# Scores in blocks of 64 rows, attention products in two crossed phases, exponentials of two banks in one instruction

## The chip, the cores and the metric

The kernel runs on one core of a Trainium2 chip. The metric is the device time of one execution in microseconds (us); smaller is better. The core has five engines that each run their own instruction list in order and wait for each other on semaphores: TensorE (PE in the profile, its weight loads PEld), VectorE (DVE), ScalarE (ACT), GpSimd (POOL) and SyncE (SP, which here only issues DMAs).

## What is computed

Sixteen images of 3x256x256 are turned to grey, filtered with two 3x3 Scharr kernels, and the absolute values of the two results are added and halved; with 128 text rows this gives 384 rows of 256 features for each image. Then follow a layer norm, sliding-window causal attention (16 heads of 16 features, window 64, a linear position term), a residual, a second layer norm, and a mixture of 8 experts (two for each row) with one shared expert.

```python
h = abs(conv(gray, scharr)).sum(axis=1) / 2
h = concatenate([h, txt], axis=1)                     # 16 x 384 x 256
xn = layernorm(h)
q, k, v = split_heads(xn @ qkv_w.T + qkv_b)           # 16 heads of 16
a = softmax(q @ k.T / 4 + slope * (m - n), where 0 <= n - m < 64)
h = h + (a @ v) @ proj_w.T + proj_b
h = h + moe(layernorm(h))                             # top 2 of 8, and a shared expert
```

## The kernel before, in words

Three stages follow each other: A, the 16 images one after the other up to the routing of each row; B, 56 tiles of 256 rows through their experts; C, the shared expert and the sum. The change is in A alone. Matrices that need more than f16 are held as a high and a low f16 half, and a product is three matmuls (high by high, high by low, low by high).

In A an image is worked in four quads of four heads; quad q holds the heads of channel chunk q // 2 (each chunk is 8 heads, 16 partitions each), and `parity` zeroes the heads that the quad leaves out. T is 3 tiles of P = 128 rows, N is 384. PSUM banks 0 to 3 hold the scores of the quad's four heads, banks 4 and 5 the sums over values and over ones, banks 6 and 7 (FB, FB + 1) everything else in turn. One quad goes through these steps:

- `smax` (PE): a mask with the position term is written to the four banks (`mask_a`, by an identity), then q by k of each tile of 128 rows against its 192 keys is added; 12 products of 32 rows by 128 columns.
- `row_max` (DVE): the largest score of each row, four reductions over two banks each, 512 columns for each bank.
- `max_turn`, `masks`, `score` (PE): the maxima are turned, and the scores are computed a second time, with keys on the partitions: a mask, then k_h by q_h, k_l by q_h, and a third product of `k_a` with `aug_r`, in which `aug_r` carries the low half of q and the negative maximum. Three heads do their first two products before `aug_r` is there, the fourth after it. 36 products for a quad.
- `augment` (DVE): makes `aug_r` from the turned maxima.
- `softmax_exp` (ACT): the exponential of each bank as it gets ready, four instructions.
- `attend` (PE): exponentials by values into bank 4 and by ones into bank 5, f32, four heads on four column groups; 24 products that run as 48 instructions.

Between these steps each engine's order, written out by hand in its `body`, holds the image's other work: for image i also the front of image i + 1 (`conv`, `edge_abs`, `edge_sum`, `root`, `norm_scale`, `norm1_rows`, `front_x`, `xt_high`, `xt_low`, `qk`, `k_out`, `q_out`, `k_low`, `q_low`), the tail of image i - 1 (`row_sums`, `normalise`, `ao_high`, `by_rows` for the projection, `residual`, `norm2_stats`, `norm2_rows`, `x2_high`, `x2_low`, `tail_logits`, `route_scores`) and the routing of image i - 2 (`route_choice`, `position`, `slots`, `places`). `attend(i, q - 1)` stands on PE behind `smax(i, q)`, so that it runs while DVE takes the maxima. On POOL the images 0 to 7 also carry the loading and splitting of an expert's weights (`weights_split`, `weights_in`), between `ao_low(i - 1, 1)` and `to_gray(i + 2)`; behind `to_gray` stands `gray_high` on ACT, and behind that, on ACT, `norm1_rows(i + 1)`.

Of the kernel before, what the change touches and what calls it, by code (L numbers as in the profile page):

```python
# [26 lines left out]
P = 128  # L27
IMG = 256
# [6 lines left out]
SPAN = P + WINDOW  # L35
# [34 lines left out]
def program(nc, x, txt, scharr, qkv_w, qkv_b, proj_w, proj_b, gate_w, gate_b, w1, b1, w3, b3, w2, b2,  # L70
# [16 lines left out]
    with ExitStack() as ctx:  # L87
# [41 lines left out]
        with ExitStack() as pa:  # L129
# [6 lines left out]
            mask_a = sa("mask_a", [P, HEADS, SPAN], F16)  # L136
            mask_t = sa("mask_t", [P, 512], F16)
# [23 lines left out]
            ab = sa("ab", [P, 2, IMG])  # L161
# [11 lines left out]
            qs = sa("qs", [P, 2, N])  # L173
            q_h = sa("q_h", [P, 2, 2, N], F16)
            q_l = sa("q_l", [P, 2, 2, N], F16)
# [9 lines left out]
            prob = sa("prob", [P, 2, G, 512])  # L185
# [32 lines left out]
        with ExitStack() as pe_:  # L218
# [25 lines left out]
            "x_in", "txt_in", "gsum", "gsum0", "gray", "gray_hi", "gray_lo", "gray_z", "gray_st", "strip", "conv", "absd", "edge", "hp", "var1", "rst1", "xn1", "xT", "xTh", "xTl",  # L244
            "qk", "q_ev", "vps", "vaug", "q_hi", "k_hi", "q_lo", "k_lo", "k_m", "k_au", "smax", "mx", "mxT", "aug", "st", "exp", "av",
# [212 lines left out]
        def _(pe):  # L458
# [57 lines left out]
            def smax(n, q):  # L516

                c, pr = q // 2, q % 2
                for pair in (1, 0):
                    need(pe, s["exp"], 16 * n + 4 * q - 2 * pair)  # L520
                    for g in range(2 * pair, 2 * pair + 2):
                        nc.tensor.matmul(ps[:, g, 0:P], ident_h[:, :], mask_a[:, head_of(q, g), WINDOW:], start=True, stop=False,
                                         skip_group_check=True)
                        nc.tensor.matmul(ps[:, g, P:512], ident_h[:, :],
                                         mask_a[:, head_of(q, g), :].rearrange("p (a w) -> p a w", a=1).to_broadcast([P, 2, SPAN]),
                                         start=False, stop=False, skip_group_check=True)
                for pair in (1, 0):
                    for t in range(T):
                        lo, hi, at = (0, P, 0) if t == 0 else (t * P - WINDOW, (t + 1) * P, P + (t - 1) * SPAN)
                        for g in range(2 * pair, 2 * pair + 2):  # L530
                            r = slice(32 * g, 32 * g + 32)
                            last = nc.tensor.matmul(ps[:, g, at:at + hi - lo], q_h[r, pr, c, t * P:(t + 1) * P], k_h[r, c, lo:hi],
                                                    start=False, stop=True, skip_group_check=True)
                    last.then_inc(s["smax"], 1)

            def max_turn(n, q):

                pe.wait_ge(s["mx"], 8 * n + 2 * q + 2)
                for t in range(T):
                    last = nc.tensor.matmul(ps[:, 0, t * P:(t + 1) * P], mx[:, q % 2, t, :], ident_h[:, :], start=True, stop=True)  # L540
                last.then_inc(s["mxT"], 1)

            def masks(heads):

                for g in heads:
                    nc.tensor.matmul(ps[:, g, :], ident_h[:, :], mask_t[:, :], start=True, stop=False, skip_group_check=True)  # L546

            def score(q, g, j, step):

                c, pr = q // 2, q % 2  # L550
                w = min(SPAN, N - j * P)
                km, qn, at = slice(j * P, (j + 1) * P), slice(j * P, j * P + w), j * SPAN
                r = slice(32 * g, 32 * g + 32)
                kk, qq = ((k_h[r, c, km], q_h[r, pr, c, qn]), (k_l[r, c, km], q_h[r, pr, c, qn]), (k_a[r, q, km], aug_r[r, qn]))[step]
                ins = nc.tensor.matmul(ps[:, g, at:at + w], kk, qq, start=False, stop=step == 2, skip_group_check=True)  # L555
                if j == T - 1 and step == 2:
                    ins.then_inc(s["st"], 1)

            def masks_and_first(n, q):

                pe.wait_ge(s["mx"], 8 * n + 2 * q + 1)
                masks(ORDER[0:2])
                max_turn(n, q)
                masks(ORDER[2:3])
                for step in range(2):
                    for j in range(T):
                        for g in ORDER[0:3]:
                            score(q, g, j, step)

            def scores(n, q):  # L570

                pe.wait_ge(s["aug"], 4 * n + q + 1)
                pe.wait_ge(s["k_au"], 2 * n + q // 2 + 1)
                masks(ORDER[3:4])
                for j in range(T):
                    score(q, ORDER[0], j, 2)
                    score(q, ORDER[3], j, 0)
                    score(q, ORDER[1], j, 2)
                for j in range(T):
                    score(q, ORDER[2], j, 2)  # L580
                    score(q, ORDER[3], j, 1)
                for j in range(T):
                    score(q, ORDER[3], j, 2)

            def attend(n, q):

                if q % 2 == 0:
# [1158 lines left out]
```

## Time and profile before

| what | us |
|---|---|
| median of 3 runs (1278.99 to 1279.09) | 1279.03 |
| the profiled execution | 1278.93 |
| its span in the profile | 1277.2 |
| mean granted TensorE clock over the span | 0.955 of full |

The profile is of one execution. Its span runs from the first to the last instruction; the time of the execution holds 1.7 us more. Busy shares are averages over stages with different limits, so the text looks at stretches of stage A and at one image in them. A matmul's own duration in the profile holds its passage through the array; what it takes from the next one is the distance between their starts.

### The profile page before, as it was taken

To read this page: it belongs to the slowest core of one execution; us is meant where nothing else is said; L and a number is where in the kernel's file an instruction comes from. 1 tells how busy PE (TensorE), PEld (TensorE's weight loads), DVE (VectorE), ACT (ScalarE), POOL (GpSimd) and SP (SyncE) were. 2 spreads that over 40 slices of the span, in tenths; PEclk is the share of its full clock that TensorE was granted. 3 is DMA by queue.
4 is the path that set the end of the run, shared out by engine and by line. 5 is a ranking of instruction groups with operands and counts; after the bars stand their busy time and mean duration, and the time that the engine had idled before them with its cause. 6 is when DMAs were issued, how large, how long until landed. Compare 5 with 4: busy or idle time off the path is not lost.

```text
span 1277.2 us, 39399 instructions
## 1 busy us (share of the span) xinstructions
PE 1098.8 (86%) x13738; PEld 828.3 (65%) x13739; DVE 878.3 (69%) x2263; ACT 699.4 (55%) x1601; POOL 592.6 (46%) x636
## 2 busy tenths in 40 slices
PE   2758988788889999999999239999999999999997
PEld 1435655555556666666666228999999999866665
DVE  4535778877888788887787526666666666657776
ACT  2434565556456666666664116666666666544443
POOL 5556577767856565555543311111111111167765
PEclk9969999999999999999999659999999999999999
DMA  8542354345323332233310242222222222347665
GB/s 233 126 116 61 107 143 113 106 124 148 97 83 117 116 93 78 78 103 116 92 52 27 83 148 76 84 82 82 82 82 82 82 82 82 109 152 218 209 209 166
DMA packets 115564, 141.75 MB, mean 111 GB/s; under 512 B 11210, under 2 KB 94962, under 8 KB 115442
## 3 DMA queue, kind: packets, MB, share of 16 engines
q1 hardware_dynamic: 90226, 85.59, 21.8%
q0 software_dynamic: 25216, 54.46, 15.8%
q8 instruction: 85, 1.39, 0.5%
q14 instruction: 37, 0.30, 0.1%
HBM read 92.41 MB, written 52.47 MB: 113 GB/s over the span
## 4 chain that ended last, share of the span: by engine, by line
PE 56%; ACT 12%; DVE 12%; POOL 10%; issue 6%; DMA 3%; SPq 1%; ACTq 0%; DVEq 0%; POOLq 0%
PE ps L260 14%; PE ps L262 14%; PE ps L261 14%; ACT prob L901 4%; PE ps L555 3%; PE ps L546 3%; PE ps L595 3%; ACT xn L856 2%; DVE mx L1171 2%; PE ps L737 2%; POOL stage L1568 2%; POOL w_h L1569 2%; ACT k_a L893 1%; DVE x L1199 1%; PE ps L496 1%
## 5 line engine op out<-in xcount | busy, mean ns | idle before, releaser
L901 ACT ACTIVATE prob<-ps 128x512 f32<-128x512 f32 x256 | 131.9, 601 | 127.6 <-PE ps L555 127.6
L260 PE MATMUL ps<-xe_h,w_h 128*128 128x256 f16 (+1 forms) x672 | 184.6, 275 | 1.3 <-DVE xe_l L1421 1.3
L997 ACT ACTIVATE u<-ps,bias 128x256 f32<-128x256 f32 (+3 forms) x216 | 106.9, 495 | 143.0 <-PE ps L262 142.1
L262 PE MATMUL ps<-xe_h,w_l 128*128 128x256 f16 (+1 forms) x672 | 184.2, 274 | 0.0
L261 PE MATMUL ps<-xe_l,w_h 128*128 128x256 f16 (+1 forms) x672 | 184.2, 274 | 0.0
L1416 DVE TENSOR_TENSOR hT_l<-hs,hT_h 128x256 f16<-128x256 f32 (+3 forms) x216 | 98.0, 454 | 122.3 <-ACT hs L1006 119.2
L1507 POOL TENSOR_TENSOR one_p<-zero 128x1 f32<-128x1 f32 x103 | 21.9, 213 | 344.7 <-DVE yo L1428 306.5
L1409 DVE SCALAR_TENSOR_TENSOR prd<-ps,bias,u 128x256 f32<-128x256 f32 (+3 forms) x216 | 110.3, 510 | 41.8 <-ACT u L997 27.6
L260 PE MATMUL ps<-w_h,hT_h 128*128 (+3 forms) x480 | 131.3, 274 | 8.2 <-DVE hT_l L1416 7.8
L262 PE MATMUL ps<-w_h,hT_l 128*128 (+3 forms) x480 | 130.7, 272 | 0.0
L261 PE MATMUL ps<-w_l,hT_h 128*128 (+3 forms) x480 | 130.5, 272 | 0.0
L1171 DVE TENSOR_REDUCE mx<-ps 128x4 f16<-128x768 f32 x128 | 122.1, 954 | 0.0
L1651 POOL DMA_INDIRECT yg<-ys_scratch,idxc x96 | 100.2, 1044 | 31.5 <-issue 31.3
L1005 ACT ACTIVATE hT_h<-prd 128x256 f16<-128x256 f32 (+3 forms) x216 | 94.2, 436 | 36.2 <-DVE prd L1409 36.2
L1557 POOL DMA_INDIRECT xs_scratch<-xn,idx x96 | 94.6, 986 | 26.9 <-issue 25.4
L546 PE MATMUL ps<-mask_t,ident_h 128*128 128x512 f16 x256 | 92.3, 402 | 4.7 <-DVE mx L1171 4.7
L595 PE MATMUL ps<-prob,v_pad 128*32 128x192 f32 (+1 forms) x1536 | 92.8, 313 | 1.3 <-ACT prob L901 1.3
L1006 ACT ACTIVATE hs<-prd 128x256 f32<-128x256 f32 (+3 forms) x216 | 91.8, 425 | 0.0
L595 PE MATMUL ps<-prob,ones_v 128*32 128x192 f32 (+1 forms) x1536 | 91.2, 309 | 0.0
L1526 POOL TENSOR_TENSOR k_a<-k_a,aug_k 128x768 f16<-128x768 f16 x32 | 52.4, 1638 | 76.4 <-ACT k_a L893 76.3
L1179 DVE TENSOR_TENSOR aug_r<-q_l,ps 128x384 f16<-128x384 f16 x64 | 35.5, 554 | 73.5 <-PE ps L540 73.5
L1545 POOL TENSOR_TENSOR aoT_l<-aof,aoT_h 128x384 f16<-128x384 f32 x32 | 29.1, 911 | 117.0 <-ACT aoT_h L914 117.0
(217 smaller groups left out, 3095.4 us busy)
## 6 DMA issues: line engine op xcount, KB each, us to landing
xg<-xs_scratch SPq DMA_DIRECT2D x56, 256.0 KB, 3.0
ys_scratch<-yo POOLq DMA_DIRECT2D x56, 256.0 KB, 2.9
strip<-gray_scratch SPq DMA_DIRECT2D x96, 144.0 KB
xin<-in_x_dram SPq DMA_DIRECT2D x32, 384.0 KB, 4.7
h_scratch<-h SPq DMA_DIRECT2D x16, 384.0 KB, 2.4
x_scratch<-x SPq DMA_DIRECT2D x16, 384.0 KB, 3.3
x2c<-x_scratch SPq DMA_DIRECT2D x16, 384.0 KB, 3.5
h1c<-h_scratch SPq DMA_DIRECT2D x16, 384.0 KB, 3.3
```

The lines of the kernel that those rows point to most:

```text
L260: nc.tensor.matmul(out_ap, lh, rh, start=start, stop=False)
L261: nc.tensor.matmul(out_ap, lh, rl, start=False, stop=False)
L262: return nc.tensor.matmul(out_ap, ll, rh, start=False, stop=stop)
L546: nc.tensor.matmul(ps[:, g, :], ident_h[:, :], mask_t[:, :], start=True, stop=False, skip_group_check=True)
L595: last = nc.tensor.matmul(ps[32 * g:32 * g + 32, bank, j * P:j * P + w], lhs, prob[:, q % 2, g, j * SPAN:j * SPAN + w], start=q % 2 == 0 a ...
L901: nc.scalar.activation(prob[:, q % 2, g, :], ps[:, g, :], ACT.Exp).then_inc(s["exp"], 1)
L997: nc.scalar.activation(u3[0:m, o, 0:width], ps[0:m, 2 * o, 0:width], ACT.Identity, bias=bias).then_inc(s[nm + "u3"], 1)
L1171: nc.vector.tensor_reduce(out[:, 1:T], ps[:, g:g + 2, P:P + 2 * SPAN].rearrange("p g (t w) -> p t g w", t=2), AX, ALU.max).then_inc(s["mx" ...
L1409: nc.vector.scalar_tensor_tensor(prd[0:m, o, 0:width], ps[0:m, 2 * o + 1, 0:width], bias, u3[0:m, o, 0:width], ALU.add, ALU.mult).then_inc ...
L1416: nc.vector.tensor_tensor(hT_l[0:m, par, c, 0:width], hs[0:m, o, 0:width], hT_h[0:m, par, c, 0:width], ALU.subtract).then_inc(s[nm + "hl"], 1)
L1557: nc.gpsimd.indirect_dma_start(out=xs_d, out_offset=bass.IndirectOffsetOnAxis(ap=idx[:, t, k:k + 1], axis=0), in_=xn2[:, par, t, :], in_of ...
L1651: nc.gpsimd.indirect_dma_start(out=yg[:, par, t, k, :], out_offset=None, in_=ys_d, in_offset=bass.IndirectOffsetOnAxis(ap=idxc[:, par, t, ...
```

## The change

It changes how A lays out the scores and in which order its work is issued:

- Scores stand in blocks of 64 rows: in `smax` a block of 64 rows has the 128 keys that end with it, in the second pass a block of 64 keys has the 128 rows that begin with it. Each half of the partitions holds its own block, so each head's bank holds 384 columns in place of 512, and the products are 32 rows by 64 columns. The turned maxima go to columns 384 to 511 of banks 0 to 2.
- All score products of a quad stand behind `aug_r`; the four masks stand ahead of the turn (`masks_and_turn`). `smax` and the scores raise one semaphore each at their end.
- `row_max` is two reductions, `softmax_exp` two instructions over two banks each.
- `attend` is in two phases; in phase 0 the first 64 keys of each tile meet the values while the last 64 meet the ones, in phase 1 the other way round. The phases stand apart in PE's order, with other work between them.
- q is scaled in its weights. `q_out` writes f16 (`q_n`), `q_low` is done once for a chunk out of PSUM (before: twice, out of SBUF), and PE waits for it (`q_lo`) where it waited for `q_ev`.
- `edge_abs` goes; `edge_sum` takes the absolute values while it adds, out of PSUM.
- In the orders: `position` ahead of `conv(i + 1, 0)`, `xt_high` ahead of `row_sums`, `xt_low` ahead of `normalise`, `q_low(i + 1, 0)` ahead of `row_max(i, 3)`.

```diff
             def smax(n, q):
...
+                for at, g in enumerate(ORDER):
+                    need(pe, s["exp"], 8 * n + 2 * q - 1 + at // 2)
+                    nc.tensor.matmul(ps[:, g, 0:P], ident_h[:, :], mask_a[:, head_of(q, g), 0, :], start=True, stop=False, skip_group_check=True)
...
+                for t in range(T):
+                    for f in range(2):
+                        n0 = t * P + HALF * f
+                        lo = max(0, n0 - WINDOW)
+                        for g in ORDER:
+                            r = slice(32 * g, 32 * g + 32)
+                            last = nc.tensor.matmul(ps[HALF * f:HALF * (f + 1), g, (t + 1) * P - (n0 + HALF - lo):(t + 1) * P], q_h[r, pr, c, n0:n0 + HALF],
+                                                    k_h[r, c, lo:n0 + HALF], start=False, stop=True, skip_group_check=True)
+                last.then_inc(s["smax"], 1)
...
+            def masks_and_turn(n, q):
+
+                pe.wait_ge(s["mx"], 8 * n + 2 * q + 1)
+                masks((2, 3))
                 pe.wait_ge(s["mx"], 8 * n + 2 * q + 2)
+                masks((0, 1))
                 for t in range(T):
+                    last = nc.tensor.matmul(ps[:, t, N:512], mx[:, q % 2, t, :], ident_h[:, :], start=False, stop=True, skip_group_check=True)
                 last.then_inc(s["mxT"], 1)
...
+            def scores(n, q):
...
+                pe.wait_ge(s["aug"], 4 * n + q + 1)
+                pe.wait_ge(s["k_au"], 2 * n + c + 1)
+                for step in range(3):
                     for j in range(T):
+                        for f in range(2):
+                            m0 = j * P + HALF * f
+                            w = min(P, N - m0)
+                            km, qn = slice(m0, m0 + HALF), slice(m0, m0 + w)
+                            for g in ORDER:
...
+                                last = nc.tensor.matmul(ps[HALF * f:HALF * (f + 1), g, j * P:j * P + w], kk, qq, start=False, stop=step == 2,
+                                                        skip_group_check=True)
+                last.then_inc(s["st"], 1)
...
+            def attend(n, q, cross):
...
+                    pe.wait_ge(s["exp"], 8 * n + 2 * q + 2)
...
                 for j in range(T):
+                    for f in range(2):
+                        m0 = j * P + HALF * f
+                        w = min(P, N - m0)
+                        keys = slice(HALF * f, HALF * (f + 1))
                         for g in range(G):
+                            lhs = v_pad[keys, j, head_of(q, g), :] if f == cross else ones_v[keys, q % 2, :]
+                            last = nc.tensor.matmul(ps[32 * g:32 * g + 32, 4 + (f != cross), m0:m0 + w], lhs,
...
             def body(i, par, back1, back2, last):
                 smax(i, 0)
                 if back1:
-                    attend(i - 1, 3)
+                    attend(i - 1, 3, 0)
                 pe.wait_ge(s["k_lo"], 2 * i + 2)
-                pe.wait_ge(s["q_ev"], 2 * i + 2)
+                pe.wait_ge(s["q_lo"], 2 * i + 2)
                 value(range(2))
-                masks_and_first(i, 0)
+                if back1:
+                    attend(i - 1, 3, 1)
+                masks_and_turn(i, 0)
                 value(range(2, T))
                 scores(i, 0)
...
                 smax(i, 2)
-                attend(i, 1)
+                attend(i, 1, 0)
                 if back1:
                     pe.wait_ge(s["h1"], 2 * i)
                 if not last:
                     front_x(i + 1)
-                masks_and_first(i, 2)
+                attend(i, 1, 1)
+                masks_and_turn(i, 2)
                 scores(i, 2)
...
                 smax(i, 3)
-                attend(i, 2)
+                attend(i, 2, 0)
                 if not last:
                     pe.wait_ge(s["k_lo"], 2 * i + 3)
-                    pe.wait_ge(s["q_ev"], 2 * i + 3)
+                    pe.wait_ge(s["q_lo"], 2 * i + 3)
                 if back1:
                     pe.wait_ge(s["xn2"], i)
                     turn_rows(xn2[:, 1 - par], s["xT2"])
-                masks_and_first(i, 3)
+                attend(i, 2, 1)
+                masks_and_turn(i, 3)
                 scores(i, 3)
...
             def softmax_exp(n, q):
+                act.wait_ge(s["st"], 4 * n + q + 1)
+                need(act, s["av"], 4 * n + q - 1)
+                for g in (2, 0):
+                    nc.scalar.activation(prob[:, q % 2, g:g + 2, :], ps[:, g:g + 2, 0:N], ACT.Exp).then_inc(s["exp"], 1)
...
             def edge_sum(n, f):
+                dve.wait_ge(s["conv"], 2 * n + f + 1)
...
+                nc.vector.tensor_reduce(h[:, f, :], ps[:, FB + f, :].rearrange("p (q w) -> p w q", q=2), AX, ALU.add, apply_absolute_value=True
+                                        ).then_inc(s["edge"], 1)
...
+            def q_low(n, c):
+                dve.wait_ge(s["q_ev"], 2 * n + c + 1)
+                nc.vector.scalar_tensor_tensor(q_l[:, c, :], ps[:, FB + 1, 0:N], bq4[:, c:c + 1], q_n[:, c, :],
+                                               ALU.add, ALU.subtract).then_inc(s["q_lo"], 1)
...
             def row_max(n, q):
...
+                dve.wait_ge(s["smax"], 4 * n + q + 1)
+                for g in (2, 0):
+                    nc.vector.tensor_reduce(mx[:, pr].rearrange("p t (g r) -> p g t r", g=G)[:, g:g + 2, :, col],
+                                            ps[:, g:g + 2, 0:N].rearrange("p g (t w) -> p g t w", t=T), AX, ALU.max).then_inc(s["mx"], 1)
...
             def body(i, par, back1, back2, last):
                 k_low(i, 1)
+                q_low(i, 1)
                 row_max(i, 0)
...
-                q_low(i, 0, 1)
...
-                q_low(i, 1, 0)
...
-                q_low(i, 1, 1)
-                if back1:
                     norm_scale(i - 1, 1)
                 if not last:
                     k_low(i + 1, 0)
+                    q_low(i + 1, 0)
 
                 row_max(i, 3)
```

## Rows read from the trace of the kernel before

**Rows 1.** Stretches: busy time of each engine, then granted clock and DMA.
```profile
101.75:365.87 264.12, 220.80 (x3538) 148.37 (x3537) 202.27 (x517) 146.94 (x300) 186.91 (x180) 0.95 0.44 119
365.87:700.36 334.49, 307.49 (x5101) 206.37 (x5100) 271.77 (x766) 205.95 (x421) 181.28 (x160) 0.98 0.27 83
```

**Rows 2.** Timeline of DVE, one later image: start, us, engine, line, operation.
```profile
394.74 0.56 DVE L1179 TENSOR_TENSOR aug_r<-q_l,ps 128x384 f16<-128x384 f16 x1 [0.80 <-PE ps L540]
...
405.19 0.55 DVE L1179 TENSOR_TENSOR aug_r<-q_l,ps 128x384 f16<-128x384 f16 x1 [0.98 <-PE ps L540]
...
415.18 0.56 DVE L1179 TENSOR_TENSOR aug_r<-q_l,ps 128x384 f16<-128x384 f16 x1 [0.44 <-PE ps L540]
...
423.92 0.55 DVE L1179 TENSOR_TENSOR aug_r<-q_l,ps 128x384 f16<-128x384 f16 x1 [0.44 <-PE ps L540]
...
432.66 0.55 DVE L1179 TENSOR_TENSOR aug_r<-q_l,ps 128x384 f16<-128x384 f16 x1 [0.50 <-PE ps L540]
```

**Rows 3.** Groups of instructions over the span, shapes apart: busy, mean ns, idle before.
```profile
L901 ACT ACTIVATE prob<-ps 128x512 f32<-128x512 f32 x256 | 131.9, 601 | 127.6 <-PE ps L555 127.6
L1171 DVE TENSOR_REDUCE mx<-ps 128x4 f16<-128x768 f32 x128 | 122.1, 954 | 0.0
...
L1153 DVE SCALAR_TENSOR_TENSOR q_l<-qs,parity,q_h 128x384 f16<-128x384 f32 x64 | 55.1, 862 | 2.0 <-ACT q_h L887 1.5
L1170 DVE TENSOR_REDUCE mx<-ps 128x2 f16<-128x256 f32 x128 | 54.1, 422 | 7.3 <-PE ps L532 7.1 <-issue 0.2
...
L1102 DVE TENSOR_TENSOR h<-ab 128x256 f32<-128x256 f32 x32 | 21.3, 665 | 7.7 <-ACT ab L842 7.7
L1159 DVE SCALAR_TENSOR_TENSOR k_l<-ps,bq,k_h 128x384 f16<-128x384 f32 x32 | 19.8, 618 | 11.1 <-ACT k_h L875 10.6
...
L870 ACT CAST xT_h<-ps 128x768 f16<-128x768 f32 x16 | 12.6, 790 | 4.9 <-PE ps L496 4.7
```

**Rows 4.** Timeline of PE in the same image, quad 2.
```profile
420.22 0.53 PE L595 MATMUL ps<-prob,v_pad 128*32 128x192 f32 x8
...
421.54 0.40 PE L595 MATMUL ps<-prob,v_pad 128*32 128x128 f32 x8
421.76 0.40 PE L595 MATMUL ps<-prob,ones_v 128*32 128x128 f32 x8
422.09 0.88 PE L496 MATMUL ps<-ident,xn 128*128 128x128 f32 x6
422.80 0.59 PE L546 MATMUL ps<-mask_t,ident_h 128*128 128x512 f16 x2
423.54 0.34 PE L540 MATMUL ps<-ident_h,mx 128*128 128x128 f16 x3
...
424.03 0.40 PE L555 MATMUL ps<-q_h,k_h 32*128 32x192 f16 x9
424.26 0.39 PE L555 MATMUL ps<-q_h,k_l 32*128 32x192 f16 x9
```

**Rows 5.** Timeline of ACT behind the scores of quad 2.
```profile
425.32 2.06 ACT L901 ACTIVATE prob<-ps 128x512 f32<-128x512 f32 x4 [1.37 <-PE ps L555]
427.25 0.32 ACT L848 ACTIVATE lnv<-mv,eps 128x3 f32<-128x3 f32 x1
...
429.03 1.58 ACT L856 ACTIVATE xn<-h,nmr,nwt 128x256 f32<-128x256 f32 x3 [0.76 <-DVE nmr L1131]
430.52 0.56 ACT L881 ACTIVATE qs<-ps,bq 128x384 f32<-128x384 f32 x1
```

**Rows 6.** Stretches from the `aug_r` of quad 3 to that of quad 0, two images.
```profile
432.66:444.79 12.13, 11.22 (x154) 7.12 (x153) 7.50 (x21) 8.16 (x16) 5.92 (x4) 0.86 0.59 185
266.35:276.80 10.45, 9.54 (x154) 6.55 (x153) 7.40 (x20) 8.16 (x16) 6.56 (x5) 1.00 0.52 165
```

**Rows 7.** Timeline of POOL, then of ACT, in an earlier image.
```profile
237.53 0.91 POOL L1545 TENSOR_TENSOR aoT_l<-aof,aoT_h 128x384 f16<-128x384 f32 x1 [2.29 <-ACT aoT_h L914]
...
252.88 1.58 ACT L856 ACTIVATE xn<-h,nmr,nwt 128x256 f32<-128x256 f32 x3
```

More of the change, by code:

```diff
@@ L518, in smax @@
                 c, pr = q // 2, q % 2
[L519 to L526, printed above, removed]
@@ L536, in max_turn @@
[L536 to L541, printed above, removed]
+                for at, g in enumerate(ORDER):
+                    need(pe, s["exp"], 8 * n + 2 * q - 1 + at // 2)
+                    nc.tensor.matmul(ps[:, g, 0:P], ident_h[:, :], mask_a[:, head_of(q, g), 0, :], start=True, stop=False, skip_group_check=True)
+                    nc.tensor.matmul(ps[:, g, P:N], ident_h[:, :],
+                                     mask_a[:, head_of(q, g), 1, :].rearrange("p (a w) -> p a w", a=1).to_broadcast([P, T - 1, P]),
+                                     start=False, stop=False, skip_group_check=True)
@@ L559, in masks_and_first @@
[L559 to L565, printed above, removed]
-                    for j in range(T):
[L567 to L574, printed above, removed]
-                for j in range(T):
[L576 to L583, printed above, removed]
@@ L585, in attend @@
-            def attend(n, q):
-                if q % 2 == 0:
-                    need(pe, s["aof"], 2 * n + q // 2)
-                pe.wait_ge(s["exp"], 16 * n + 4 * q + G)
-                for j in range(T):
-                    w = min(SPAN, N - j * P)
-                    for bank in (4, 5):
-                        for g in range(G):
-                            lhs = v_pad[:, j, head_of(q, g), :] if bank == 4 else ones_v[:, q % 2, :]
-                            last = nc.tensor.matmul(ps[32 * g:32 * g + 32, bank, j * P:j * P + w], lhs,
-                                                    prob[:, q % 2, g, j * SPAN:j * SPAN + w],
-                                                    start=q % 2 == 0 and j == 0, stop=q % 2 == 1 and j == T - 1, skip_group_check=True)
-                last.then_inc(s["av"], 1)
+                    nc.tensor.matmul(ps[:, g, 0:N], ident_h[:, :], mask_t[:, :].rearrange("p (a w) -> p a w", a=1).to_broadcast([P, T, P]),
+                                     start=True, stop=False, skip_group_check=True)
@@ L658, in body @@
                 pe.wait_ge(s["vaug"], 2 * i + 2)
+                if back2:
+                    position(i - 2)
                 if not last:
                     conv(i + 1, 0)
-                if back2:
-                    position(i - 2)
                 smax(i, 1)
-                attend(i, 0)
+                attend(i, 0, 0)
                 if back2:
@@ L712, in _ @@
             images(pe, body)
-            attend(B - 1, 3)
+            attend(B - 1, 3, 0)
+            attend(B - 1, 3, 1)
             position(B - 2)
@@ L836, in _ @@
             act.wait_ge(s["bias_done"], 3)
-            def edge_abs(n, f):
-                act.wait_ge(s["conv"], 2 * n + f + 1)
-                need(act, s["edge"], 2 * n + f)
-                nc.scalar.activation(ab[:, :, :], ps[:, FB + f, :].rearrange("p (q w) -> p q w", q=2), ACT.Abs, scale=0.5).then_inc(s["absd"], 1)
             def root(n, k):
@@ L886, in q_high @@
                 for pr in range(2):
[L887 removed]
+                    nc.scalar.activation(q_h[:, pr, c], q_n[:, c, :], ACT.Copy, scale=parity[:, pr:pr + 1]).then_inc(s["q_hi"], 1)
             def k_mask(n, c):
@@ L925, in _ @@
             gray_high(1)
-            edge_abs(0, 0)
-            edge_abs(0, 1)
             root(0, 0)
@@ L946, in body @@
                     ao_high(i - 1, 1)
-                if not last:
-                    edge_abs(i + 1, 0)
-                    edge_abs(i + 1, 1)
                 softmax_exp(i, 1)
@@ L1342, in body @@
                     route_logits(i - 1)
-                if not last:
-                    q_low(i + 1, 0, 0)
-                if back1:
                     route_scores(i - 1)
```

110 lines of the change are left out of this document (47 added, 63 removed).

## Prediction

> **What bounds the kernel now.** I first cut the span into stretches. Stage A has two regimes [rows 1]: from the first `aug_r` of image 1 to that of image 7 six images take 264.12 us, 44.0 each; from there to the last `aug_r` of image 15, 8.75 images take 334.49 us, 38.2 each. In both, no engine but PE is near full, and PE's 307 of 334 us is no bound either, since its durations overlap.
>
> Then I read one later image by the starts of `aug_r`, one for each quad [rows 2]: the distances are 10.45 us (quad 3 to quad 0), 9.99 (0 to 1), 8.74 (1 to 2) and 8.74 (2 to 3), 37.92 together. The chain of waits runs round in each of them: maxima on DVE, turn on PE, `aug_r` on DVE, scores on PE, exponentials on ACT, and then through other work of the image to the next maxima. So what an edit is worth depends on which of that other work ends last.
>
> In the six earlier images POOL ends last [rows 7]: `ao_low` starts at 237.53, the weights and `to_gray` follow, and ACT reaches `norm1_rows` only at 252.88. From `ao_high` (0.5 us ahead of 237.53) to the end of `norm1_rows` (254.46) 17.5 us pass that the change doesn't touch; the other 26.5 of the 44.0 run through quads 2, 3 and the next quad 0.
>
> **The change part by part.** Durations first.
>
> - Maxima: now 2 x (0.42 + 0.95) us busy [rows 3]; after, two reductions of 768 elements, each like the 954 ns one. That is 0.84 less for a quad, of which I count 0.7, since one reduction's end overlaps the next one's start; two take 1.8 us from start to end.
> - Exponentials: four of 601 ns, 1.93 us to the next instruction [rows 3, 5]. After, two of 768 elements; ACT's copy of 768 elements out of PSUM takes 790 ns [rows 3], so 1.48 us. But the first now starts after all scores, not after the first head's.
> - Scores: now 9 products of 192 and 128 columns start in 0.23 us [rows 4], three heads side by side. After `aug_r` now come half a mask matmul and 18 products, and the exponentials start 1.40 us after `aug_r`'s start [rows 2, 5]. After, 72 products of up to 128 columns stand there, four heads by two halves. If all eight run side by side, 9 rounds of 128 columns take 9 x 0.054 = 0.48 us (8 attend instructions of 128 columns start in 0.22 us, 0.109 for a round of f32 [rows 4]; f16 takes half). With `aug_r`, the start and the last product's 0.2 us the exponentials start at 1.36 us: no change. If none overlap, at the pace of the 9 products (25.6 ns each) 72 take 1.84 us, 1.36 more. No row shows eight tiles; rows 4 show that three row groups (the score products) and four column groups (`attend`) do run side by side, which is nearer to the first end. I take 0.48.
> - `attend`: 1.87 us now (420.22 to the drain before 422.09 [rows 4]). After, each phase has 6 rounds of 0.109 = 0.65 us if its two row halves run side by side, 1.2 if not (11 rounds). The lower end for the same reason. Each phase costs about 0.1 us more for the drain that rows 4 show wherever the tile shape changes.
> - Masks: four of 384 columns, three rounds of 0.054 each, 0.16 us; the two behind the second maximum put 0.32 us ahead of the turn, where nothing stands now. From the turn to `aug_r` 0.38 us stay (423.54 to 423.92 [rows 2, 4]).
> - `q_low`: four of 862 ns become two like `k_low`, 618 ns [rows 3]. On its new place it waits for `q_out`.
> - `edge_sum`: 665 ns now; a reduction of 512 elements lies between the 422 ns of 256 and the 954 ns of 768, at 0.69, so nothing [rows 3]. `edge_abs` leaves ACT, whose idle time ahead of the exponentials (127.6 us [rows 3]) covers it: nothing either.
>
> Now the walk, `aug_r` at 0, each step in the order of its engine. Steps that the change leaves alone keep the distances that they have in that image.
>
> *3 to 0 (now 10.45).* Scores end 1.1, exponentials 1.36 to 2.84. `x2_high` is done before, so `x2_low` runs 0.5 to 1.45. PE: router logits 1.5, two `qk` of 0.98 to 3.9, masks and `smax` to 4.85, phase 0 to 5.6. DVE: router scores to 4.9, `k_low`, `q_low` to 6.05, maxima to 7.76. PE: `value` 6.07 to 7.4, phase 1 to 8.1, masks, turn, `aug_r` at 9.25. Gain 1.20.
>
> *0 to 1 (now 9.99).* DVE sets it: `normalise`, `v_out` and the routing choice to 4.05, with the choice out at 3.3; `position` and `conv` follow on PE to 4.5, `edge_sum` to 5.2, `slots` to 6.15, maxima to 7.96. PE's phase 1 ends 7.5, masks and turn, `aug_r` at 8.71. Gain 1.28.
>
> *1 to 2 (now 8.74).* Exponentials end 2.84 (now 3.33), `root`, `norm_scale` 4.35, `norm1_rows` ends 6.0 (now 6.6), `front_x` to 6.75. Now the masks follow; after the change phase 1 (to 7.5) and four masks do. `aug_r` at 8.62. Gain 0.12: what the exponentials save, the second phase takes.
>
> *2 to 3 (now 8.74).* Here the change loses. On ACT `q_out(i + 1, 0)` stands behind `norm2_rows`, which waits for `norm_scale` (429.03 and 430.52 [rows 5]). After the change `q_low` needs `q_out`, and DVE holds `row_max(i, 3)` and PE holds the turning of xn2 behind `q_low`. Exponentials end 2.84, variances 3.3, scale 4.85, `norm2_rows` 6.5, `q_out` 6.98, `q_low` 7.62; maxima end 9.37 (now 7.3). PE waits from 5.15 to 7.66, then turns xn2 (0.7), phase 1 to 9.15, masks, turn, `aug_r` at 10.27. Loss 1.53.
>
> Sum: 36.85 for an image in place of 37.92, 1.07 less; 8.75 images give 9.4 us. In the six earlier images the 26.5 us become about 3.3 (from `norm1_rows` through `front_x`, phase 1, masks and turn to `aug_r`, part of it at the lower clock), 10.3, 9.25, and 2.84 to the end of the next exponentials: 25.7 with no fall of the clock on the way. I count nothing. Image 0 and stages B and C: nothing. 1278.9 - 9.4 = 1269.5 for the profiled execution, whose time stands 0.1 from the median.
>
> *The clock.* In one image quads 3 to 0 took 12.13 us at a mean granted clock of 0.86, in another 10.45 at 1.00 [rows 6]: a fall to 1.2 GHz for 3.4 us (0.14 of 12.13, doubled) cost 1.68 us. Over the later images the granted clock was 0.98 [rows 1], 13 us at 1.2 GHz, some four falls. After the change PE has two waits of over 2 us in each image (for `q_low`, for the choice). I add two falls, 3.4 us: **1273**.
>
> **A rule against it.** The score row shows starts 25.6 ns apart on average [rows 4], which the widths explain (192 columns, three at a time). The Trainium skill, "TensorE: Matmul & The Clock Gate", Part 1 ("Wait — 56ns, not 53.3ns?"), says that back-to-back starts never get closer than about 25 ns however narrow the product; by that 72 products take 1.8 us, as in the second rival. Its Part 3 gives 4 ns between tiles that differ, and by that the walk stands. No row has as many narrow products in a line.
>
> **The rivals.**
>
> - *Slower: the clock falls.* If each of the 15 images has one fall more, in the wait for `q_low`, 25 us are added to 1269.5: 1295. It decides from six falls on (9.4 / 1.68); at about six the kernel stands where it was. For: waits of over 2 us, where PE is now nearly always busy (307 of 334 us [rows 1]); against: some four falls in 8.75 images now, though every quad has waits.
> - *Slower: score products start one at a time.* 1.36 us more behind `aug_r` delays 1 to 2 by 1.36, 3 to 0 by 1.0, 2 to 3 by 0.9 (`norm2_stats` covers the rest), 0 to 1 not at all (the choice covers it): 3.3 x 15 = 49, so 1319.
> - *Slower: the row halves of a phase don't overlap.* 0.6 in three transitions and 1.0 in 0 to 1: 2.8 x 8.75 + 1.8 x 6 = 35, so 1305.
> - *Faster than forecast: shorter stretches of PE work keep the clock up.* The falls of both regimes, about seven, go: 12 us, 1258. Against: in the earlier images PE still waits for POOL.
>
> **How the numbers follow.** Forecast (1265 to 1276) 0.38; about six falls, near the time before, 0.16; the clock slower 0.20; one at a time 0.08; no overlap of halves 0.08; clock kept up 0.10. A measurement tells 0.2% (2.6 us) from no change. Faster 0.48, same 0.16, slower 0.36. The range 1258 to 1298 leaves out the two dear rivals and a little of the clock's; within "faster" alone it is 1256 to 1276.
>
> **What would show it.** The exponential at about 0.78 us, two for a quad; the reductions at 0.95, none of 0.42; `aug_r` distances of 9.25, 8.7, 8.6, 10.3; DVE idle ahead of `q_low` with ACT's `q_out` as its releaser, about 2 us in each image; the phases at 0.65 us each; score starts within 0.5 us. The prediction is wrong if score products or phases take twice that, if the granted clock in the later images is under about 0.95, or if something covers the wait for `q_low`.

## The result, and the profile after

The changed kernel took 1304.09 us (median of 4 runs, 1297.61 to 1304.78), the kernel before 1279.01 beside it: a ratio of 1.0188, 95% interval 1.0154 to 1.0221. The forecast was 1273; the kernel got slower. The profiled execution has a span of 1302.8 us at a mean granted clock of 0.911, against 1277.2 and 0.955.

First the two regimes of stage A, in windows from `aug_r` to `aug_r` as in [rows 1] (length, busy time of PE, PEld, DVE, ACT, POOL, granted clock, DMA share, GB/s):

```profile
99.89:372.27 272.38, 203.97 (x5843) 147.32 (x5842) 172.54 (x458) 128.19 (x241) 183.69 (x180) 0.87 0.43 116
372.27:726.50 354.23, 281.84 (x8460) 206.78 (x8458) 241.27 (x677) 179.19 (x336) 177.22 (x160) 0.92 0.26 80
```

The later images lost 19.7 us (354.23 against 334.49) and the six earlier ones 8.3 (272.38 against 264.12); the rest of the span gained 2.4 (1.9 ahead of image 1, 0.5 behind the last `aug_r`). That is the 25.6 us between the spans. In both regimes the granted clock fell, from 0.98 to 0.92 and from 0.95 to 0.87.

One later image by its starts of `aug_r` on DVE, quads 0 to 3 and the next quad 0, as in [rows 2]:

```profile
537.15 0.62 DVE L1163 SCALAR_TENSOR_TENSOR aug_r<-q_l,parity,ps 128x384 f16<-128x384 f16 x1 [1.64 <-PE ps L547]
...
547.48 0.62 DVE L1163 SCALAR_TENSOR_TENSOR aug_r<-q_l,parity,ps 128x384 f16<-128x384 f16 x1 [1.38 <-PE ps L547]
...
556.43 0.61 DVE L1163 SCALAR_TENSOR_TENSOR aug_r<-q_l,parity,ps 128x384 f16<-128x384 f16 x1 [1.72 <-PE ps L547]
...
568.60 0.61 DVE L1163 SCALAR_TENSOR_TENSOR aug_r<-q_l,parity,ps 128x384 f16<-128x384 f16 x1 [2.53 <-PE ps L547]
...
578.11 0.62 DVE L1163 SCALAR_TENSOR_TENSOR aug_r<-q_l,parity,ps 128x384 f16<-128x384 f16 x1 [1.65 <-PE ps L547]
```

The distances are 10.33 (0 to 1), 8.95, 12.17 and 9.51, 40.96 in all where 37.92 stood before. The same four distances as windows show where the clock is low, as [rows 6] did for one image of before:

```profile
537.15:547.48 10.33, 8.34 (x270) 5.73 (x268) 8.08 (x21) 2.11 (x4) 6.51 (x6) 0.83 0.01 3
547.48:556.43 8.95, 7.24 (x231) 5.79 (x231) 6.62 (x22) 5.60 (x11) 3.14 (x4) 1.00 0.01 4
556.43:568.60 12.17, 9.02 (x225) 6.33 (x225) 7.04 (x20) 7.85 (x16) 9.03 (x9) 0.86 0.56 162
568.60:578.11 9.51, 8.38 (x251) 6.31 (x252) 6.35 (x19) 5.73 (x11) 2.63 (x2) 1.00 0.54 183
```

Quads 0 and 2 each hold about 3.4 us at 1.2 GHz (12.17 x 0.14 x 2; a granted clock of 0.5 is 1.2 GHz), the others none. What PE waited for in this image (us in total, times, longest):

```profile
PE ps L495 <- DVE q_l L1139: 2.4, 1, 2.4
PE ps L564 <- DVE aug_r L1163: 2.1, 3, 0.7
PE ps L603 <- DVE chosen L1233: 1.9, 1, 1.9
PE ps L495 <- ACT xn L845: 1.0, 1, 1.0
```

The two long waits, for `chosen` (`position`, L603) and for `q_low` (ahead of `turn_rows`, L495), stand in the two quads whose clock is low. The images from 8 to 14 all took 40.92 to 41.04 us, with the same two low places.

The groups that answer to [rows 3], then PE's score products and ACT's exponentials of a later quad, which answer to [rows 4, 5]:

```profile
L1155 DVE TENSOR_REDUCE mx<-ps 128x6 f16<-128x768 f32 x128 | 116.6, 956 | 4.4 <-PE ps L530 3.8
...
L889 ACT ACTIVATE prob<-ps 128x768 f32<-128x768 f32 x128 | 96.8, 808 | 229.7 <-PE ps L564 229.7
...
L1087 DVE TENSOR_REDUCE h<-ps 128x256 f32<-128x512 f32 x32 | 22.0, 688 | 12.8 <-PE ps L486 12.6
...
L1139 DVE SCALAR_TENSOR_TENSOR q_l<-ps,bq,q_n 128x384 f16<-128x384 f32 x32 | 19.6, 614 | 25.5 <-ACT q_n L870 25.3
```

```profile
548.15 0.36 PE L564 MATMUL ps<-q_h,k_h 32*64 32x128 f16 x24 [0.71 <-DVE aug_r L1163]
548.33 0.42 PE L564 MATMUL ps<-q_h,k_l 32*64 32x128 f16 x24
548.56 0.39 PE L564 MATMUL ps<-aug_r,k_a 32*64 32x128 f16 x24
```

```profile
549.02 1.51 ACT L889 ACTIVATE prob<-ps 128x768 f32<-128x768 f32 x2 [8.42 <-PE ps L564]
```

So the single instructions came out as forecast (0.78, 0.95, 0.69 and 0.62 us were expected), and 72 score products do start side by side: 24 in 0.18 and 24 in 0.23 us, 7.5 to 9.6 ns each.

### The profile page after: what moved, and what is told of

It is laid out like the page before. It is cut to its first block, busy times and chain, and to the rows that moved or that the text cites. A ratio compares the mean times of both kernels' runs of the same rounds, so it can differ in the third digit from the quotient of the medians.

```text
span 1302.8 us, 51342 instructions
## 1 busy us (share of the span) xinstructions
PE 1049.5 (81%) x19882; PEld 825.5 (63%) x19883; DVE 812.8 (62%) x2103; ACT 648.7 (50%) x1441; POOL 583.8 (45%) x636
## 4 chain that ended last, share of the span: by engine, by line
PE 57%; DVE 11%; POOL 10%; ACT 9%; issue 7%; DMA 3%; SPq 1%; DVEq 0%; ACTq 0%; POOLq 0%
PE ps L259 13%; PE ps L261 12%; PE ps L260 12%; PE ps L584 5%; PE ps L537 4%; ACT prob L889 3%; PE ps L564 3%; ACT xn L845 3%; PE ps L495 3%; DVE aug_r L1163 2%; PE ps L732 2%; POOL stage L1548 2%; POOL w_h L1549 2%; PE ps L486 2%; POOL xs_scratch L1537 1%
## 5 line engine op out<-in xcount | busy, mean ns | idle before, releaser
L889 ACT ACTIVATE prob<-ps 128x768 f32<-128x768 f32 x128 | 96.8, 808 | 229.7 <-PE ps L564 229.7
L1487 POOL TENSOR_TENSOR one_p<-zero 128x1 f32<-128x1 f32 x103 | 19.7, 192 | 344.9 <-DVE yo L1408 306.5
L1163 DVE SCALAR_TENSOR_TENSOR aug_r<-q_l,parity,ps 128x384 f16<-128x384 f16 x64 | 39.4, 615 | 149.8 <-PE ps L547 149.8
L584 PE MATMUL ps<-prob,ones_v 64*32 64x128 f32 (+1 forms) x3072 | 120.7, 288 | 2.9 <-issue 1.9
L1155 DVE TENSOR_REDUCE mx<-ps 128x6 f16<-128x768 f32 x128 | 116.6, 956 | 4.4 <-PE ps L530 3.8
L584 PE MATMUL ps<-prob,v_pad 64*32 64x128 f32 (+1 forms) x3072 | 118.0, 286 | 1.0 <-ACT prob L889 1.0
L495 PE MATMUL ps<-ident,xn 128*128 128x128 f32 x192 | 38.3, 355 | 96.4 <-ACT xn L845 63.4
L584 PEld LDWEIGHTS ps<-prob,ones_v 64*32 64x32 f32 x3072 | 82.5, 114 | 18.3 <-issue 17.8
L495 PEld LDWEIGHTS ps<-ident,xn 128*128 128x128 f32 x192 | 28.8, 182 | 102.6 <-issue 76.4
```

The costliest lines, as they stand in the source:

```text
L495: last = nc.tensor.transpose(ps[:, FB + k, t * P:(t + 1) * P], src[:, t, k * P:(k + 1) * P], ident[:, :])
L584: last = nc.tensor.matmul(ps[32 * g:32 * g + 32, 4 + (f != cross), m0:m0 + w], lhs, prob[keys, q % 2, g, j * P:j * P + w], start=q % 2 == ...
L889: nc.scalar.activation(prob[:, q % 2, g:g + 2, :], ps[:, g:g + 2, 0:N], ACT.Exp).then_inc(s["exp"], 1)
L1155: nc.vector.tensor_reduce(mx[:, pr].rearrange("p t (g r) -> p g t r", g=G)[:, g:g + 2, :, col], ps[:, g:g + 2, 0:N].rearrange("p g (t w) - ...
```

## The experiments

**Theory.** PE's two long waits of each image are each followed by 3.4 us at 1.2 GHz, and that is where the later images lost their time. **Rivals.** The walk itself got longer, whatever the clock; or the smaller products cost more by themselves. All are edits of the changed kernel; the kernel before ran beside them at 1277.5 to 1277.8, 1.2 to 1.5 us below its time beside the changed kernel, which did not run again. Distances and clocks are of the one profiled execution of each.

| run | median us | ratio to before (95%) |
|---|---|---|
| added products in both waits | 1280.45 | 1.0039 (1.0020 to 1.0059) |
| in the wait for `q_low` alone | 1284.30 | 1.0065 (1.0040 to 1.0090) |
| `q_out` first | 1275.30 | 0.9984 (0.9970 to 0.9998) |
| `conv` first | 1285.23 | 1.0052 (1.0035 to 1.0068) |
| both orders | 1270.77 | 0.9926 (0.9899 to 0.9954) |
| both orders, added products | 1270.80 | 0.9938 (0.9921 to 0.9954) |
| added products, one bank per exponential | 1283.77 | 1.0051 (1.0035 to 1.0067) |
| added products, phases together | 1266.88 | 0.9914 (0.9897 to 0.9930) |
| phases together | 1265.23 | 0.9907 (0.9887 to 0.9927) |
| phases together, both orders, added products | 1244.04 | 0.9737 (0.9724 to 0.9750) |
| phases together, both orders | 1244.52 | 0.9742 (0.9728 to 0.9755) |
| added products, no `k_l` products | 1274.04 | one run |

**Work in the waits.**

```diff
+            def keep(n):
+
+                for _ in range(n):
+                    nc.tensor.matmul(ps[:, 4, N:512], ident_h[:, :], ident_h[:, :], start=False, stop=False, skip_group_check=True)
...
                 if back2:
+                    keep(24)
                     position(i - 2)
...
                 attend(i, 2, 0)
+                if back1:
+                    keep(28)
                 if not last:
                     pe.wait_ge(s["k_lo"], 2 * i + 3)
```

> The changed kernel with products added whose result nobody reads: 24 of 128x128 on TensorE ahead of its wait for chosen, 28 ahead of its wait for k_low and q_low of quad 3, in every image that has these waits. Nothing else differs. Theory of the clock: the two waits of each image are each followed by 3.4 us at 1.2 GHz; with work in the waits the granted clock of the later images goes from about 0.83 towards 0.97, both slow stretches go, each worth 1.3 to 1.7 us of an image where the stretch holds products of the walk, so the period of a later image falls from 40.96 to about 38 us and the time to 1276 to 1284 us. Rival, the longer walk (q_low, the second attend phase and the masks on the path, whatever the clock): the waits end with the same releasers, 1302 to 1306 us or a little more for the added products. Rival, the smaller products cost more by themselves: no change either, 1302 to 1306 us.

The time fell by 23.6 us though work was added (the seven runs lay between 1277.0 and 1285.7, the profiled one is the lowest). Windows of one later image of this kernel, quads 0 to 3:

```profile
484.12:493.08 8.96, 8.27 (x294) 6.40 (x292) 7.60 (x22) 2.11 (x4) 5.28 (x6) 1.00 0.02 4
493.08:502.03 8.95, 7.26 (x231) 5.78 (x231) 6.62 (x22) 5.61 (x11) 4.38 (x5) 1.00 0.02 4
502.03:512.65 10.62, 9.09 (x253) 6.86 (x253) 7.01 (x20) 7.84 (x16) 7.46 (x8) 1.00 0.65 186
512.65:522.15 9.50, 8.37 (x251) 6.30 (x252) 6.34 (x18) 5.72 (x11) 4.19 (x3) 1.00 0.56 184
```

The granted clock is 1.00 in all four; the two quads that had it lose 1.37 and 1.55 us, the other two don't move. The wait for `q_low` ends at the same place: `turn_rows` starts 8.00 us after `aug_r` in the changed kernel (564.43 - 556.43) and 8.01 with the added products (510.04 - 502.03). Only what follows differs. The changed kernel (first fence: `turn_rows`, masks, turn) and this one:

```profile
564.43 1.48 PE L495 MATMUL ps<-ident,xn 128*128 128x128 f32 x6 [2.44 <-DVE q_l L1139]
...
567.28 1.11 PE L537 MATMUL ps<-mask_t,ident_h 128*128 128x384 f16 x4
568.23 0.33 PE L547 MATMUL ps<-ident_h,mx 128*128 128x128 f16 x3
```

```profile
510.04 0.84 PE L495 MATMUL ps<-ident,xn 128*128 128x128 f32 x6 [0.82 <-issue]
...
511.61 0.82 PE L537 MATMUL ps<-mask_t,ident_h 128*128 128x384 f16 x4
512.27 0.33 PE L547 MATMUL ps<-ident_h,mx 128*128 128x128 f16 x3
```

From `turn_rows` to the turn 3.80 us pass in the one and 2.23 in the other. The clock is shown, and with it its price: the later images take 329.58 us in this profile, at a granted clock of 1.00, 24.65 less than in the changed kernel. It also shows what is left without it: 38.03 us for an image against 37.92 before. The walk by itself gained nothing.

> As the kernel with added products in both waits, but with the 28 in the wait for q_low alone. Theory of the clock: one of the two slow stretches goes, the distance of aug_r from quad 2 to quad 3 falls from 12.17 to about 10.5 us while that from quad 0 to quad 1 stays at 10.3, and the time is about half way, 1288 to 1294 us. Both rivals: no change, 1302 to 1306 us.

Quad 2 to 3 was 10.62 as expected, but the time came out below the range: the wait for `chosen`, left as it was, was followed by a low clock in some images (10.27 to 10.40 in images 8 to 10 and 14) and not in others (8.91 in 11 and 12). So filling the one wait also took away some of the stretches behind the other.

**Order on ScalarE and on PE.**

```diff
+                if not last:
+                    q_out(i + 1, 0)
                 if back1:
                     norm2_rows(i - 1, 1 - par)
                 if not last:
-                    q_out(i + 1, 0)
                     q_high(i + 1, 0)
```

> The changed kernel with one step of ScalarE moved: q_out of the next image ahead of the three row instructions of norm2 (1.6 us), so that q_low on VectorE and with it TensorE's wait in quad 2 end earlier. Theory of the clock: the wait of 2.4 us for q_low becomes a wait for xn2, whose rows end 0.5 us later than now; the wait hardly gets shorter, so the slow stretch stays and the time is 1300 to 1310 us. Rival, the longer walk: it was q_low that put 1.5 us on the path, so the time falls by up to 8.75 times 1.0 to 1.5, to 1291 to 1296 us.

1275.3, 29 us less and below what both the theory and the rival expected. I had thought the rows of norm2 would end 0.5 us later; `q_out` fits into ScalarE's wait for `nmr2`, PE's wait ahead of `turn_rows` shrank from 2.44 to 1.4 us, and quad 2 to 3 took 9.55 us at a clock of 1.00. That is 1.06 of walk and 1.55 of clock. The other stretch stayed in six of eight images, and three images, two of them without it, had one in quad 3 to 0 (11.82 and 12.08 against 9.50). Those 2.3 us and more are not the clock alone: 3.4 us at half the clock hold PE back by at most 1.7 us (3.4 x 0.5). In each of the three, PE also stood idle for some 1.3 us among the score products, with no releaser that the profile shows (image 10):

```profile
510.97 0.33 PE L564 MATMUL ps<-aug_r,k_a 32*64 32x128 f16 x13
512.56 0.31 PE L564 MATMUL ps<-aug_r,k_a 32*64 32x128 f16 x11 [1.26 <-issue]
```

What that idle time is stays open.

```diff
+                if not last:
+                    conv(i + 1, 0)
                 if back2:
                     position(i - 2)
-                if not last:
-                    conv(i + 1, 0)
```

> The changed kernel with the order of the kernel before at one place: conv of the next image ahead of position, so that the 48 small products of conv run in TensorE's wait for chosen instead of behind it. Theory of the clock: the wait is broken up by work and smax of quad 1 comes sooner; the distance of aug_r from quad 0 to quad 1 falls from 10.33 to 9.0 to 9.5 us, the time to 1290 to 1297 us. If only the walk counts and position is what sets the end: conv's 0.7 us leave the path, 1296 to 1300 us. If VectorE's routing sets it: no change, 1302 to 1306 us.

Quad 0 to 1 fell to 8.79, below the range and 0.17 below that with added products, and the time came out below its range too. In images 8 to 11 both slow stretches were gone (37.85 us an image), although the wait for `q_low` had stayed at 2.5 us; in 12 to 14 stretches at 1.2 GHz came back in quads 2 and 3 (39.4 to 40.2).

> Both moves of order in the changed kernel, without any added product: q_out of the next image ahead of norm2's rows on ScalarE, conv of the next image ahead of position on TensorE. At 2.4 GHz the four distances between starts of aug_r were each measured with one of the moves or the added products: 8.79, 8.95, 9.55 and 9.51 us, 36.8 in all against 37.92 of the kernel before. Theory of the clock: the waits are shorter but still hold little work, so one slow stretch in an image stays likely (1.4 us in quad 0, 1.5 in quad 2, 2.3 in quad 3): period 37 to 39 us, time 1264 to 1278 us. Rival, the longer walk alone: the gains of the two moves add up, 19 and 29 us below the changed kernel, to 1256 us. Rival, the smaller products by themselves: no gain over either move alone, 1275 us.

> Both moves of order and added products that nobody reads: 28 of 128x128 ahead of TensorE's wait in quad 2, 12 ahead of its wait for chosen (now behind conv). Theory of the clock: no slow stretch in the later images, distances 8.8 to 8.95, 8.95, 9.55 and 9.5 us, period 36.8 to 37.0 us, that is 1.0 to 1.2 us less than 38.03 with the added products alone, 8.75 times that is 9 to 11 us: 1266 to 1271 us, and below the kernel before. Rival, the longer walk alone: the added products do nothing, the time is that of the two moves. Rival, the smaller products: no gain, 1275 to 1280 us.

1270.8 both: each distance is what its move gave alone (8.79, 8.95, 9.54 to 9.62, 9.51), so the walk's gains add. Once the waits are short, the added products change the time no more, as the second run's rival had it; 1270.8 lies in the theory's range as well, so this pair doesn't tell the two apart. What stays is a stretch at 1.2 GHz in quad 3 to 0 in one or two images (12.3 to 13.4), each time with 1.5 to 1.9 us of such idle time among the score products.

**The phases.**

```diff
                 attend(i, 2, 0)
+                attend(i, 2, 1)
                 ...
                     turn_rows(xn2[:, 1 - par], s["xT2"])
-                attend(i, 2, 1)
```

and so in the other three quads.

> The kernel with added products in both waits, with the two phases of an attend one right behind the other, ahead of what now lies between them (value, conv, front_x, turn_rows). Nothing is added or left out. Walk theory: where the part between ends late, the second phase of 0.65 us and the masks stand on the walk behind it; in quad 2, where turn_rows waits for xn2, the distance falls from 10.61 to about 10.0 us, in the others it falls by at most 0.6 or stays (row_max covers both phases): period 37.4 to 38.0, time 1274 to 1280 us. Rival, crossing is what keeps the phases apart from their own results (a phase waits for the one before it to drain): the distances grow by 0.1 to 0.3 us each, 1283 to 1290 us.

The distances were 9.18, 8.05, 10.20 and 9.17, 36.6 in all, and the time, 1266.9, lay below what either expected: crossing cost 1.45 us of an image at 2.4 GHz (0.90, 0.42 and 0.34 in three quads, while quad 0 to 1 was 0.22 shorter crossed). It shows best in quad 1 to 2, where `front_x` ends last. Crossed, then together (`turn_rows`, in the first fence the start of phase 1, masks):

```profile
499.41 0.84 PE L495 MATMUL ps<-ident,xn 128*128 128x128 f32 x6 [0.97 <-ACT xn L853]
500.19 0.31 PE L584 MATMUL ps<-prob,ones_v 64*32 64x128 f32 x4
...
500.99 0.82 PE L537 MATMUL ps<-mask_t,ident_h 128*128 128x384 f16 x4
```

```profile
491.52 0.84 PE L495 MATMUL ps<-ident,xn 128*128 128x128 f32 x6
492.20 0.81 PE L537 MATMUL ps<-mask_t,ident_h 128*128 128x384 f16 x4
```

Crossed, PE waits 0.97 us with a phase in hand, and then does that phase, 0.80 us, between `front_x` and the masks that everything waits for. Together, the phase fills the wait.

> The changed kernel with the two phases of an attend one right behind the other, and nothing added. With the added products in the waits this order measured distances of 9.18, 8.05, 10.20 and 9.17 us, 36.6 in all against 38.03 crossed. Theory that crossing costs 1.45 us of the walk in an image and the clock the rest: without the added products the slow stretches may stay, though the wait in quad 2 is 0.65 us shorter; between 36.6 (none) and 39.5 us (both), time between 1267 and 1292 us, below the changed kernel either way. Rival, that crossing cost only because the added products stood between: distances as crossed, 1302 to 1306 us.

1265.2, 39 us below the changed kernel and just below the range, from one of its parts undone. In quad 2 the clock stays up in most images (10.20); the wait for `chosen` still has its stretch in seven of eight (10.5 in most). And the six earlier images fall from 272.4 to 257.8 us. There PE does these steps almost wholly at 1.2 GHz in all three kernels. `turn_rows`, masks and `aug_r` of quad 1 to 2 in image 3: before, changed, and with the phases together:

```profile
210.72 1.25 PE L496 MATMUL ps<-ident,xn 128*128 128x128 f32 x6 [3.71 <-ACT xn L856]
211.76 1.06 PE L546 MATMUL ps<-mask_t,ident_h 128*128 128x512 f16 x2
...
213.18 0.56 DVE L1179 TENSOR_TENSOR aug_r<-q_l,ps 128x384 f16<-128x384 f16 x1 [2.50 <-PE ps L540]
```

```profile
208.39 1.51 PE L495 MATMUL ps<-ident,xn 128*128 128x128 f32 x6 [4.40 <-ACT xn L845]
209.84 0.44 PE L584 MATMUL ps<-prob,ones_v 64*32 64x128 f32 x4
...
211.27 1.46 PE L537 MATMUL ps<-mask_t,ident_h 128*128 128x384 f16 x4
...
213.08 0.61 DVE L1163 SCALAR_TENSOR_TENSOR aug_r<-q_l,parity,ps 128x384 f16<-128x384 f16 x1 [5.63 <-PE ps L547]
```

```profile
202.79 1.51 PE L495 MATMUL ps<-ident,xn 128*128 128x128 f32 x6 [3.02 <-ACT xn L844]
204.10 1.49 PE L537 MATMUL ps<-mask_t,ident_h 128*128 128x384 f16 x4
...
205.94 0.61 DVE L1162 SCALAR_TENSOR_TENSOR aug_r<-q_l,parity,ps 128x384 f16<-128x384 f16 x1 [4.09 <-PE ps L547]
```

From `front_x` to `aug_r` 2.46 us, 4.69 and 3.15, at a granted clock of 0.56, 0.52 and 0.50. The fall to 257.8 isn't crossing alone, though: with the added products the same move took the earlier images only from 268.9 to 266.4, since quad 2 to 3 then ran half at 1.2 GHz (11.8 against 10.4 in image 3).

**Single parts.**

```diff
-                for g in (2, 0):
-                    nc.scalar.activation(prob[:, q % 2, g:g + 2, :], ps[:, g:g + 2, 0:N], ACT.Exp).then_inc(s["exp"], 1)
+                for at, g in enumerate(ORDER):
+                    last = nc.scalar.activation(prob[:, q % 2, g, :], ps[:, g, 0:N], ACT.Exp)
+                    if at % 2:
+                        last.then_inc(s["exp"], 1)
```

> The kernel with added products in both waits, with the exponentials of one bank each again: four instructions of 128x384 in place of two of 128x768 in each quad; what waits for them is told after the second and the fourth, as now. From 601 ns for 512 columns and 808 ns for 768, one of 384 should take about 0.5 us, so the four take 2.0 us against 1.51. If the exponentials stand on the walk, as the prediction has it, each of the four distances grows by 0.4 to 0.5 us, the period from 38.0 to about 39.8 and the time from 1280 to 1294 to 1298 us. If they are hidden (rival), 1278 to 1284 us.

Nearer to the rival, that they are hidden. The four took 0.496 us each, but from the first start to the last end 1.64 us against 1.51, since each starts before the one ahead has ended. Three distances grew by 0.11 to 0.14 and quad 0 to 1 by nothing: 38.42 us an image. Two banks in one instruction are worth 0.4 us of an image; the later images took 331.66 us against 329.58.

```diff
-                for step in range(3):
+                for step in (0, 2):
```

> The kernel with added products in both waits, with the 24 score products of k_l and q_h left out, 48 products in place of 72 behind aug_r (so the scores lack that correction). If the products start eight side by side, as the prediction has it, 24 are three rounds, 0.16 to 0.25 us off each distance that the scores stand on (38.03 to about 37.2 to 37.5). Rival, that small products cost more by themselves (25 ns each): 0.6 us off each, to about 35.6. If the scores are not on the walk: no change.

Where the scores are on the walk, 24 products less took off 0.2 us (8.95 to 8.74, 9.51 to 9.31); quad 0 to 1 grew by 0.2, and quad 2 to 3 stayed. That is 8 ns a product, and 37.8 us an image where 37.2 to 37.5 was expected: the rival of dear small products (25 ns each) falls.

**All together.**

> All that measured a gain together: the phases one behind the other, q_out ahead of norm2's rows, conv ahead of position, and 12 added products ahead of each of TensorE's two waits. If the gains add at 2.4 GHz: 9.18 less 0.17, 8.05, 10.20 less 1.06, 9.17, that is 35.4 us for a later image against 37.92 of the kernel before, 22 us in 8.75 images, with the earlier images 2 to 5 us longer: 1255 to 1262 us. If something else (VectorE's routing choice, norm2's statistics) ends last once these are gone, they don't add: 36.3 to 36.8 us, 1266 to 1270 us.

> As the one with all gains together, without any added product. Theory of the clock: with shorter waits there are fewer slow stretches, but some stay at 1.4 to 2.3 us each; 2 to 12 us above the one with added products, 1258 to 1270 us. Rival, that the added products do nothing once the waits are short: the same time within 2 us.

1244.0 and 1244.5, 2.6% below the kernel before: better than both kernels, and without added products no worse, as the rival had it. The later images took 308.9 and 311.2 us, 35.3 and 35.6 each, so the gains add (35.4 expected). The time lies below the range because the six earlier images fell too, to 258.0 and 255.6 us, where they were expected to get longer. One later image without added products:

```profile
460.68:469.32 8.64, 7.15 (x270) 4.91 (x268) 7.60 (x22) 1.91 (x3) 5.04 (x5) 1.00 0.02 5
469.32:477.36 8.04, 7.17 (x231) 5.79 (x231) 6.62 (x22) 4.82 (x10) 3.86 (x4) 1.00 0.02 4
477.36:485.82 8.46, 7.57 (x225) 5.38 (x225) 6.91 (x19) 7.31 (x16) 6.76 (x9) 1.00 0.51 151
485.82:495.73 9.91, 8.28 (x251) 6.37 (x252) 6.44 (x18) 7.28 (x14) 5.64 (x4) 1.00 0.78 247
```

The same small products run at 2.4 GHz here with nothing added, so it isn't they that bring the clock down. Two of the images 7 to 14 still have a stretch at 1.2 GHz, in quad 3 to 0. In image 14 the score products run without a break, so its distance beside that of image 13, which has none, gives the price there, 1.70 us:

```profile
592.37:602.28 9.91, 8.28 (x251) 6.38 (x252) 6.43 (x18) 7.28 (x14) 5.62 (x4) 1.00 0.50 161
627.43:639.04 11.61, 9.97 (x251) 6.95 (x252) 6.53 (x19) 7.30 (x14) 5.53 (x4) 0.85 0.19 71
```

## Why the prediction was wrong

*Right.* The sizes of the instructions; products and row halves that run side by side; the wait for `q_low`, its place and its end (7.66 us after `aug_r` forecast, 8.00 measured); that 2 to 3 would lose and that in 1 to 2 the second phase would eat what the exponentials save. On the starts, the Trainium skill, "TensorE: Matmul & The Clock Gate", Part 1 ("Wait — 56ns, not 53.3ns?"), says that back-to-back starts never get closer than about 25 ns; the trace doesn't agree for these products on separate tiles, which start 7.5 to 9.6 ns apart, nearer to the 4 ns of its Part 3.

*The step that failed first: "I add two falls, 3.4 us".* I had named both waits, "two waits of over 2 us in each image", and counted two falls in all. There were two in each later image, 1.37 and 1.55 us on the walk, 24.65 us in all, shown by the added products. The sign that it had named for being wrong came: a granted clock of 0.92 in the later images, under about 0.95. The first rival (one fall more per image, 1295, chance 0.20) had the mechanism and half the number. Of its grounds against, "some four falls in 8.75 images now, though every quad has waits" misread before. Its trace has three stretches at 1.2 GHz there, two of them in quads 3 to 0 of 12.13 us, and in the image of [rows 2] no wait of PE was over 0.9 us, so its record told nothing of waits of 1.9 and 2.4. That the rival of row halves that don't overlap stood at 1305, next to the measured time, is chance: the 48 instructions of a phase start within 0.62 us (551.95 to 552.57 in the image shown above), so the halves do overlap. (The last rival's "about seven" for both regimes is too low as well: by the clocks of [rows 1] the earlier images alone hold 26 us at 1.2 GHz, 264.12 x 0.05 x 2, nearly eight falls.)

*The second: the walk, 36.85.* It measured 38.03 at 2.4 GHz, each distance 0.25 to 0.35 too short. The exponentials start 1.54 us after `aug_r` in three quads and 2.1 in quad 2 (558.52 against 556.43), not 1.36. And phase 1 takes 0.80 us with its drain, not 0.75, and ends later in every quad (with the added products 7.93 against 7.5 in 0 to 1); all four masks stand behind it in 0 to 1 too, where the forecast had the maxima end last. So the gain of 1.07 us an image was a loss of 0.11. Without crossing it is a gain of 1.3 (36.6).

*The third: "I count nothing" for the earlier images.* 8.3 us. The forecast had 3.3 us from `norm1_rows` to `aug_r`, part of it at the lower clock; nearly all of it was, and with the second phase it took 4.8 (`norm1_rows` ends at 208.25, `aug_r` starts at 213.08). 1.5 us in six images is 9. With the phases together and nothing added the loss turns into a gain of 6.3 us (257.8).

What stays open: which waits are followed by a low clock. The same wait of 2.4 to 2.5 us was followed by one in eight images of the changed kernel, and in images 8 to 11 with `conv` first it was not.

## What to carry to other kernels

Cross or split work only where the second half falls into a wait of its engine; behind the work that the wait was for, it is on the path: here 0.80 us stood between `front_x` and the masks, and crossing cost 1.45 us of an image in all. Count a new wait on TensorE twice, once as a wait and once as a possible stretch at 1.2 GHz behind it, and multiply by the images: the changed kernel repeated both stretches at the same places in eight images. To tell the clock from the walk, add products that nobody reads in the wait: if the wait ends where it did and what follows gets shorter, it was the clock.

## What the runs showed of the hardware

A stretch of 3.4 us at 1.2 GHz cost 1.37 us in quad 0, 1.55 in quad 2 and 1.70 in quad 3, by what stood in it. By the medians a kernel of 51342 instructions ran 23.6 us faster with some 750 products added whose result nobody reads. And the low clock sits in a repeating place: eight images of the changed kernel had both stretches, and moving `conv`, some 0.8 us of work on PE, took both away from four of them.
